# Gate logits of a mixture-of-experts layer: multiply-and-sum on VectorE in place of four-column matmuls on TensorE

### What does this kernel compute?

```python
def _layernorm(x, axis=-1, eps=1e-05): ...

def _L0_ffn_ref(x, sW1, ..., gW, gb):            # x is 6250 x 256; 4 experts, the best 2 are used
    all_out = _experts_mlp(x, eW1, eb1, eW2, eb2, eW3, eb3)
    shared = _shared_mlp(x, sW1, sb1, sW2, sb2, sW3, sb3)
    gates = jax.nn.softmax(x @ gW + gb, axis=-1)    # gW is 256 x 4
    topv, topi = jax.lax.top_k(gates, TOPK)
    topw = jax.nn.softmax(topv, axis=-1)
    sel = jnp.take_along_axis(all_out, topi[:, :, None, :], axis=-1)
    return shared + jnp.sum(sel * topw[:, :, None, :], axis=-1)

def reference(x, src, dst, ...):                 # 200000 edges
    x = x + _L0_gnn_ref(_layernorm(x), edge_index_t, ...)   # attention over the edges, then an MLP 256-1024-256
    x = x + _L0_ffn_ref(_layernorm(x)[None], ...)[0]
    return x
```

### Which lines change?

g_w (256 x 4) is first written by a DMA as four rows of 256 values to a table in DRAM and from there spread to all 128 partitions (g_rows). For each of the two tiles and each of the four experts one instruction on VectorE multiplies the normed rows by the expert's row and sums them up, with the bias as the starting value. The four-column matmuls and the `logits` semaphore go; the add of the bias goes too. TensorE's wait for the copy of the turned rows, which stood ahead of those matmuls, now stands ahead of the experts. The wait of the down layer for `ex_in` stays.

```diff
--- before.py
+++ after.py
@@ -1018,7 +1018,8 @@
         e_w1 = over_values(P, NE, 2, E1)
         e_w2 = sb("e_w2", [P, NE, E2], F32)
         e_w3 = over_values(E2 + 1, NE, D)
-        g_w = sb("g_w", [P, 2, NE], F32)
+        g_rows = sb("g_rows", [P, NE, D], F32)
+        parts = sb("parts", [TN, NT, NE, D], F32)
         s_b1 = sb("s_b1", [P, 2], F32)
         s_b2 = sb("s_b2", [P, 1], F32)
         s_b3 = sb("s_b3", [E2 + 1, D], F32)
@@ -1085,7 +1086,7 @@
         downs = sem("downs")
         x1s = sem("x1s")
         xns = sem("xns")
-        logits = sem("logits")
+        gates_out = sem("gates_out")
         lgs = sem("lgs")
         ex_in, ex_out = sem("ex_in"), sem("ex_out")
         outs = sem("outs")
@@ -1148,6 +1149,8 @@
                   .then_inc(out_done[b], 16)
 
             fetch(0, 0, False)
+            sp.dma_start(K.gate_dram.rearrange("e (n o) -> e n o", o=1), A.g_w.rearrange("n (e o) -> e n o", o=1),
+                         allow_slow_non_contiguous=True).then_inc(gates_out, 16)
             load(s_w1[:], A.s_w1.rearrange("(k p) n -> p k n", p=P))
             load(s_w2[:], A.s_w2.rearrange("(k p) n -> p k n", p=P))
             load(s_w3[:], A.s_w3)
@@ -1158,7 +1161,8 @@
                 load(e_b1[:, e:e + 1], A.e_b1[e].rearrange("(p o) -> p o", o=1))
                 load(e_b2[:, e:e + 1], A.e_b2[e].rearrange("(p o) -> p o", o=1))
             load(e_w3[E2:E2 + 1], A.e_b3.rearrange("(o e) n -> o e n", o=1))
-            load(g_w[:], A.g_w.rearrange("(k p) n -> p k n", p=P))
+            sp.wait_ge(gates_out, 16)
+            load(g_rows[:], K.gate_dram.rearrange("(o e) n -> o e n", o=1).to_broadcast([P, NE, D]))
             for k in range(2):
                 load(s_b1[:, k:k + 1], A.s_b1[k * P:(k + 1) * P].rearrange("(p o) -> p o", o=1))
             load(s_b2[:], A.s_b2.rearrange("(p o) -> p o", o=1))
@@ -1277,12 +1281,15 @@
 
             wide = g1[:].unsqueeze(2).to_broadcast([TN, NT, NE])
 
-            def gates(g, c):
+            def gates(g, b, c):
                 if is_int(g, 0):
                     dve.wait_ge(weights, WEIGHTS)
-                dve.wait_ge(logits, g + 1)
-                c.then(nc.vector.tensor_tensor(lg[:], yb_ps[:, :, 0:NE],
-                                               g_b[0:TN, :].unsqueeze(1).to_broadcast([TN, NT, NE]), ALU.add))
+                dve.wait_ge(xns, g + 1)
+                for j in range(NT):
+                    for e in range(NE):
+                        last = nc.vector.tensor_tensor_reduce(parts[:, j, e, :], xn[:, b, j, :], g_rows[0:TN, e, :], 1.0,
+                                                              g_b[0:TN, e:e + 1], ALU.mult, ALU.add, lg[:, j, e:e + 1])
+                c.then(last)
                 c.then(nc.vector.tensor_reduce(g1[:], lg[:], AX.X, ALU.max))
                 nc.vector.tensor_tensor(g2[:], lg[:], wide, ALU.subtract).then_inc(ex_in, 1)
                 dve.wait_ge(ex_out, 2 * g + 1)
@@ -1343,7 +1350,7 @@
                     spread_out(g + 1)
                 c = Chain(base)
                 if back:
-                    gates(g - 1, c)
+                    gates(g - 1, 1 - b, c)
                 if more:
                     first_norm(g + 1, 1 - b, c)
                 if not is_int(g, GR):
@@ -1429,17 +1436,6 @@
                 pe.wait_ge(xns, g + 1)
                 turn(xn[:, b])
 
-            def gate_logits(g):
-                pe.wait_ge(copied, 2 * g + 2)
-                pe.wait_ge(x1s, g + 1)
-                if is_int(g, 0):
-                    pe.wait_ge(weights, WEIGHTS)
-                for j in range(NT):
-                    for k in range(2):
-                        last = nc.tensor.matmul(yb_ps[:, j, 0:NE], xnT[:, k, j * TN:(j + 1) * TN], g_w[:, k, :],
-                                                start=k == 0, stop=k == 1)
-                last.then_inc(logits, 1)
-
             def experts(g, b, more):
                 at = mm_base(g, True)
 
@@ -1452,6 +1448,7 @@
                     last.then_inc(mms, 1)
 
                 both = (0, 1)
+                pe.wait_ge(copied, 2 * g + 2)
                 if is_int(g, 0):
                     pe.wait_ge(folded, 1)
                 if is_int(g, GR - 1):
@@ -1502,8 +1499,6 @@
                     spread_sums(g + 1)
                 if not is_int(g, GR):
                     turn_pre(g, b)
-                if back:
-                    gate_logits(g - 1)
                 if not is_int(g, GR):
                     wide_layer(g)
                 if more:
@@ -1580,6 +1575,7 @@
     K.h_dram = nc.dram_tensor("h_rows", [S.V, S.D], F32).ap()
     K.q_dram = nc.dram_tensor("q_rows", [S.V + S.P, S.D], F32).ap()
     K.kv_dram = nc.dram_tensor("kv_rows", [S.V, 2 * S.D], F32).ap()
+    K.gate_dram = nc.dram_tensor("gate_rows", [g_w.shape[1], g_w.shape[0]], F32).ap()
     K.slot_table = nc.dram_tensor("slot_table", [S.P * S.L], I32).ap()
     K.flag_table = nc.dram_tensor("flag_table", [S.ROWS + 1], F32).ap()
     K.node_table = nc.dram_tensor("node_table", [S.GROUPS * S.L + 1], F32).ap()
```

### Where does the old version spend its time?

How to read it: one execution, slowest core, us unless ns; L and a number is a source line. 1 busy time by engine, 2 the same in 40 slices (tenths; PEclk the granted TensorE clock), 3 DMA queues, 4 the chain that set the end, 5 groups by cost and what they waited for, 6 DMA issues and landing times. The chain is left out here.

```text
span 3704.1 us, 71622 instructions
## 1 busy us (share of the span) xinstructions
PE 2842.5 (77%) x15113; PEld 2244.1 (61%) x15113; DVE 3193.2 (86%) x6432; ACT 2085.1 (56%) x8578; POOL 1881.1 (51%) x1919
## 2 busy tenths in 40 slices
PE   0664447778788777777878777778777799999998
PEld 0553336566566555655656665556555688888887
DVE  9999979999999999999999999999998577777775
ACT  6332236666666666666666667666666133333333
POOL 1000057777777777777777777777776000000000
PEclk9876668988988898899898889998999799999999
DMA  2311156666666666666666666666665100000000
GB/s 97 112 68 52 42 167 196 195 196 196 196 196 195 195 196 195 196 196 195 196 196 196 195 195 197 196 195 196 195 197 172 41 25 24 23 25 23 23 23 17
DMA packets 315112, 521.54 MB, mean 141 GB/s; under 512 B 97970, under 2 KB 192291, under 8 KB 314935
## 3 DMA queue, kind: packets, MB, share of 16 engines
q0 software_dynamic: 144800, 409.84, 38.3%
q1 hardware_dynamic: 170262, 111.13, 10.5%
HBM read 551.96 MB, written 33.57 MB: 158 GB/s over the span
## 5 line engine op out<-in xcount | busy, mean ns | idle before, releaser
L682 POOL DMA_INDIRECT big<-kv_rows,att_idx x1810 | 1810.8, 1000 | 954.1 <-issue 543.8
L823 PE MATMUL att_sums_ps<-att_onehot,att_ev 128*128 128x128 f32 x7240 | 1138.9, 312 | 3.0 <-ACT denT L941 0.5
L823 PEld LDWEIGHTS att_sums_ps<-att_onehot,att_ev 128*128 128x128 f32 x7240 | 998.0, 216 | 44.0 <-issue 17.5
L910 ACT ACTIVATE att_ev<-big,att_e_act 128x32 f32<-128x32 f32 x2896 | 653.2, 307 | 43.8 <-PE att_sums_ps L826 28.3
L768 DVE TENSOR_TENSOR att_prod<-big,att_q_ps 128x1280 f32<-128x1280 f32 x362 | 537.1, 1484 | 117.6 <-DMA big<-kv_rows,att_idx 109.6
L774 DVE TENSOR_REDUCE att_raw<-att_prod 128x40 f32<-128x1280 f32 x362 | 537.9, 1486 | 0.0
L738 DVE TENSOR_TENSOR att_ev<-big,att_e_ps 128x512 f32<-128x512 f32 x724 | 487.9, 674 | 14.0 <-issue 12.1
L879 PE MATMUL att_max_ps<-ident,att_rowmax 128*16 128x128 f32 x362 | 105.1, 290 | 456.9 <-DVE att_rowmax L787 456.9
L1193 POOL TENSOR_TENSOR mlp_rstd<-mlp_var,mlp_minus_half 125x2 f32<-125x2 f32 x75 | 51.9, 692 | 746.8 <-DVE mlp_var L1236 746.8
L879 PEld LDWEIGHTS att_max_ps<-ident,att_rowmax 128*16 128x16 f32 x362 | 33.6, 93 | 584.4 <-issue 562.9
L844 PE MATMUL att_q_ps<-att_q,att_hotT 128*128 128x256 f32 x724 | 282.2, 475 | 4.1 <-DMA att_q<-q_rows 3.6
(11 more groups left out here) (196 smaller groups left out, 4738.9 us busy)
## 6 DMA issues: line engine op xcount, KB each, us to landing
att_q<-q_rows SPq DMA_DIRECT2D x362, 128.0 KB, 3.4
big<-kv_rows,att_idx POOLq DMA_INDIRECT x1810
kv_rows<-order_qkv SPq DMA_DIRECT2D x48, 256.0 KB, 2.0
big<-h_rows SPq DMA_DIRECT2D x25, 250.0 KB
big<-in_x_dram SPq DMA_DIRECT2D x25, 250.0 KB
out_dram<-mlp_res SPq DMA_DIRECT2D x25, 250.0 KB
big<-in_x_dram SPq DMA_DIRECT2D x6, 1024.0 KB
q_rows<-order_qkv SPq DMA_DIRECT2D x48, 128.0 KB, 1.7
```

Of the source, the lines that this page charges most:

```text
L682: pool.indirect_dma_start(out=kv[b][:, j, :], out_offset=None, in_=K.kv_dram, in_offset=bass.IndirectOffsetOnAxis(ap=idx[:, u, j:j + 1], a ...
L823: nc.tensor.matmul(att_ps[u % 2][:, k, :], ev[u % 2][:, j, k * P:(k + 1) * P], onehot[:, u, :], start=j == 0, stop=j == SL - 1)
L910: last = nc.scalar.activation(ev[u % 2][:, j, h * S.HD:(h + 1) * S.HD], kv[b][:, j, D + h * S.HD:D + (h + 1) * S.HD], ACT.Copy, scale=e_ac ...
```

### How fast was the old version?

| what | value |
|---|---|
| time, median of 3 runs | 3706.38 us (3705.18 to 3707.63) |
| the profiled execution | 3705.84 us, span 3704.1 us |
| busy over the span | PE 77%, DVE 86%, ACT 56%, POOL 51% |
| busy in 3200 to 3300 us | PE 99.12, PEld 82.73, DVE 70.50, ACT 34.96, POOL 6.91 us of 100 |
| granted clock in 3200 to 3300 us | 0.98 |
| chain of waits, down layer of one group to that of the next | 3217.56 to 3248.72 us |

### What happened to the run time?

New time over old: 1.0069, so slower.

| | kernel before | kernel after |
|---|---|---|
| median | 3706.02 us (3705.18 to 3707.63, 4 runs) | 3731.66 us (3730.40 to 3733.59, 4 runs) |
| span of the profiled execution | 3704.1 us | 3731.8 us |
| ratio after to before | | 1.0069, 95% interval 1.0057 to 1.0080 |
| PE busy, 3200 to 3300 us | 99.12 us | 95.58 us |
| DVE busy, 3200 to 3300 us | 70.50 us | 79.25 us |

The account below looks back on a forecast made before the run. TensorE was taken to bind the dense stage, delayed by VectorE's later ex_in signal: 24 groups times 1.1 us is 26 us, less 1 or 2 us for the missing matmuls, 3706.4 + 25 = 3731 us, range 3714 to 3758 us.

Parts of the forecast that it names:

- The price of the multiply-and-sums: On VectorE ahead of the ex_in signal: eight multiply-and-sums of 125x256, 0.43 us each, 3.4 us together.
- The matmuls taken off TensorE: Ahead of the wide layer: without eight four-column matmuls (0.94 us) it starts perhaps 0.1 us sooner, 1 or 2 us in all.
- TensorE stands about 1.0 us before the down layer: At the down layer's wait for ex_in: about 1.0 us idle plus 0.1 to 0.2 us pipeline refill, in 24 groups.
- The delay goes round: From group to group: VectorE starts from TensorE's expert results, so the next group does not absorb the delay.
- VectorE's own chain does not bind: VectorE's pass stays below TensorE's delay, because its 3.11 us standing for the exponential shrink to about 0.5 us.
- The new loads cost nothing: At the start: gate-row loads are over before VectorE first asks for them, some 40 us later; no time added.
- The way to the other side: Strongest counter-case: multiply-and-sums overlap to 0.31 us each, 2.5 us in all, signal just meets down layer; within 0.2%: 8%.

### Why the prediction's time was right, and its sum only in part

Predicted were 3731 us, with 3714 to 3758 as the range and 88% for slower; measured 3731.66 us against 3706.02. The main cause is the one that the prediction named, and it makes about 20 of the 25.6 us: the down layer of TensorE waits for a signal (ex_in) that VectorE now gives 3.2 us later (3.73 us after the gates begin, where it was 0.56). With that one wait taken away, nothing else changed, the kernel took 3714.6 us, and everything behind the second down layer of the dense stage took 770.9 us, against 790.8 with the wait and 770.4 in the kernel before. But the forecast took 24 steps of 1.1 us and nothing else, and the truth is about 20 us from the steps and 5 us from a term that had been put at zero. Two misses cancelled. That the time was met to a microsecond is luck; that it would rise, and why, is not.

- **The price of the multiply-and-sums: right.** 0.43 us each and 3.4 us together were predicted; they start 0.40 us apart and take 3.3 us. Each is followed by a read of the accumulator of 85 ns on average, which lies within that distance. The Trainium skill, "VectorE: DVE Perf Modes", section "Two Vector instructions with no wait between them", says that an operation which also writes out its accumulator is two instructions, the main one and the read. The trace agrees, with 192 of each.
- **The matmuls taken off TensorE are worth 0.1 us a step, 1 or 2 us in all: small, as forecast, but in fact nothing.** The wide layer starts 0.86 us after the start of ScalarE's copy with them and without them. With the eight matmuls put back the steps were as long as without (791.1 against 790.8 us behind the second down layer).
- **TensorE stands about 1.0 us before the down layer and loses 1.1 us, in each of 24 steps: right in the wait, a little high in its price, wrong in the number.** Its weight loads stood 1.04 us, but only in 11 of the 23 steps from the second down layer to the last. In 11 of the 12 others the wide layer ran 1.69 us slower (8.71 us, not 7.02), the granted clock near its head being 0.51 and not 1.00, and this gave VectorE the time it needed. The step up to such a down layer is 0.81 us longer than one of the kernel before at full clock, and the down layer takes 7.17 us instead of 7.07, so that the next step is 0.12 us longer too: 0.93 us in all, and 11 of them are 10 us.
- **The delay goes round, and VectorE's own chain does not bind: right.** VectorE waits 0.56 us for TensorE's expert results in the changed kernel as in the one before, and its wait for the exponential shrank from 3.11 to 0.27 us, where about 0.5 had been forecast.
- **The clock: not in the prediction at all.** Between the second and the last down layer there are 5 slow wide layers in the kernel before and 11 in the changed one. Six more at 1.69 us are 10 us; with the 10 us of the waits this is what the steps lost. It does not follow that the loss would be half without these falls: in the changed kernel with only the fetch of group 1 issued earlier, two neighbouring wide layers near the end stayed fast; the wait then simply stood in both steps, and they took 31.96 and 31.90 us. The cause was not the hole where the gate matmuls had been: without the wait for the signal that hole was still there, and 5 were slow. With the matmuls put back and the wait kept, it was every second one. So the slow wide layers come with the wait. The Trainium skill, "TensorE: Matmul & The Clock Gate", section "HAM oscillation — how this bites in real kernels", describes a loop in which TensorE waits for data in every pass and the clock falls in every pass. The trace agrees in that a wait of about 1 us in the loop goes with twice as many falls. It differs in that the clock also falls in one step of four of the kernel before, where TensorE is busy 99% of the time and, in the 31 us ahead of a slow wide layer, its weight loads stand 0.51 us at the longest. Why every second step, and not every step or every third, no run here shows.
- **The new loads cost nothing, being over before VectorE asks for the gate rows: the step that failed.** The gate rows were in time, asked for 33 us before their first use. What came late was what stands behind them in the same queue, the rows of group 1. The write of the gate table, 1024 pieces of four bytes, made the next issue take 6.73 us instead of 0.43 and later ones longer too, and the fetch went out 30.8 us after the first instead of 17.0; VectorE waited 14.6 us for it, where it had waited 8.2 us for TensorE. With only these DMAs added, the kernel before became 9.3 us slower (5.9 to 12.6). With the fetch moved ahead of them, the changed kernel became 4.1 us faster. The stretch from the first matmul of the dense stage to its second down layer took 67.2, 69.7, 70.8 and 72.7 us in four kernels with the late fetch, the last two with one more load in the queue, against 62.2 in the kernel before and 63.3 with the fetch moved ahead; so its share of the 25.6 us is 5 us in the profiled execution, and could be some us more or less in another.
- **The way to the other side, 0.31 us for each multiply-and-sum and no wait left, 3706 us:** the instruction wasn't that fast. What was measured is that the time is back at that of the kernel before once the wait and the late fetch are gone: with both taken away, the ratio was 1.0001 (0.9992 to 1.0010), although VectorE still did all eight. VectorE had the slack; in the steps it is only the place of the work ahead of the signal that cost time.

### What carries over to other kernels?

Before work moves to an engine with slack, look for the signals that this engine gives behind the new work, and ask of each wait whether it is still needed: here the down layer's wait guarded an accumulator that the gates no longer read, and striking it out gave back 17 us. Count new DMAs by what stands behind them in their queue, not by when their own data is needed. And where the sum of a prediction meets the time, check its terms all the same: here the steps had been put 5 us too high and the start 5 us too low.

### What did the runs show of the hardware that was not expected?

- A step with a wait of 1.04 us and one without it alternate together with the clock: when the granted clock falls to 0.50 or 0.51 near its head, the wide layer takes 8.71 us instead of 7.02, and that delay hides the wait of its own step. Each of the two losses thus shows in every second step only.
- Removing matmuls from the stretch ahead of the wide layer (TensorE busy in the 3 us there 2.10 us instead of 2.88) did not by itself change how often the clock fell: 5 of 23 wide layers were slow with the hole (and no wait), and 5 of 23 in the kernel before.
- Behind one DMA of 4 KB in four-byte pieces, from DRAM to DRAM, the issue of the following 256 KB load took 5.3 to 6.7 us (0.43 without it), and those of the two after it 3.3 to 5.4 us together (1.43 without it), in every kernel that had it. The Trainium skill, "DMA: Bandwidth & Descriptors", section "Why small descriptors are slow (HBM only)", states a fixed cost for every small piece; the runs agree in direction, but they don't show the cost of one piece, and none has the same 4 KB in larger pieces.
